# Masking a banded score product by contraction rows and 32-row corner products

### What is the reference?

```python
qh = q.reshape(Bsz, Tlen, N_HEAD, HEAD).transpose(0, 2, 1, 3)
kh = k.reshape(Bsz, Tlen, N_HEAD, HEAD).transpose(0, 2, 1, 3)
vh = v.reshape(Bsz, Tlen, N_HEAD, HEAD).transpose(0, 2, 1, 3)
scores = jnp.einsum('bhqd,bhkd->bhqk', qh, kh) * scale
dist = jnp.abs(idx[None, :] - idx[:, None])
scores = jnp.where(dist[None, None] > WINDOW, -jnp.inf, scores)
attn = jax.nn.softmax(scores, axis=-1)
y = jnp.einsum('bhqk,bhkd->bhqd', attn, vh)
...
x = x + jnp.tanh(g_xattn[0]) * _L0_xattn_ref(_layernorm(x, axis=-1), ctx_1024, ctx_1024, W_proj, b_proj)
x = x + jnp.tanh(g_ffn[0]) * _L0_ffn_ref(_layernorm(x, axis=-1), Wg, W1, W2, W3)
```

### Which lines change?

The score bank is no longer opened by a mask product over all its columns. Eight more contraction rows are added to the score product (99 rows become 107): KS gets, for each key, a one in the row of its block of 32 keys, modulo 8, and QS gets -1e30 in the three rows whose blocks are too far from the query's block. What is left are triangles in blocks of 32 by 32, at the two ends of the window. They are added afterwards by products of 32 identity columns each, which write 32 partitions: four products of 128 columns at an inner key tile, six of 64 columns at the first and last. In the maxima's pass the two mask products, for the two ends of the band, become one strided product for the inner query tiles. The rows of ones are no longer loaded at the start; 11 rows of KS and 8 of QS are loaded after the stacking of the first batch.

```diff
--- before.py
+++ after.py
@@ -43,7 +43,10 @@
 QUAD = 32
 BAND = QUAD + 2 * WINDOW
 PARTS = 6 * HD
-ROWS = PARTS + 3
+BLOCKS = 8
+ROWS = PARTS + 3 + BLOCKS
 GROUP = 4
 NG = H // GROUP
 
@@ -126,6 +129,20 @@
 
 
 
+def block_rows():
+    key, query = (np.arange(T // 2) // (QUAD // 2) % BLOCKS for _ in range(2))
+    r = np.arange(BLOCKS)[:, None]
+    keys = np.concatenate([np.ones((3, T // 2), bool), key[None, :] == r])
+    far = np.isin((r - query[None, :]) % BLOCKS, (3, 4, 5))
+    neg = int(np.float32(NEG).view(np.uint32)) >> 16
+    one = 0x3F80
+    k = np.where(keys, np.uint32(one << 16 | one), np.uint32(0)).view(np.int32)
+    q = np.where(far, np.uint32(neg << 16 | neg), np.uint32(0)).view(np.int32)
+    return (np.ascontiguousarray(np.tile(k, (1, B // 2 * H))), np.ascontiguousarray(np.tile(q, (1, B // 2 * H))))
 
 
 SCAN_UNIT = ((6, 7, 8, 9, 10, 11, 12, 13), (0, 1, 1, 2, 2, 3, 3, 4), (0, 1, 1, 2, 2, 3, 3, 4))
@@ -227,7 +244,7 @@
     return steps[v] if v < len(steps) else []
 
 
-def build(nc, x, ctx_in, ctx_t, g_xattn, g_ffn, wp, bp, wg, w1, w2, w3, cst, pad, ones, out, xs):
+def build(nc, x, ctx_in, ctx_t, g_xattn, g_ffn, wp, bp, wg, w1, w2, w3, cst, pad, krows, qrows, out, xs):
     steps = schedule()
 
     pm_use = {}
@@ -424,8 +441,6 @@
             sp.dma_start(CT[:, :, :], ctx_t[:, :, 0:T]).then_inc(ct_in[0], 16)
             sp.dma_start(CF[:, :], cst[:, :]).then_inc(const_in, 16)
             sp.dma_start(C[:, 0, :, :], ctx_in[0:T, :].rearrange("(t p) d -> p t d", p=P)).then_inc(ctx_in_ready[0], 16)
-            sp.dma_start(KS[PARTS:ROWS, :, :, :].rearrange("p a h t -> p (a h t)").bitcast(I32), ones
-                         ).then_inc(ones_in, 16)
             sp.dma_start(GT[:, 0:1], g_xattn.partition_broadcast(P)).then_inc(small_in, 16)
             sp.dma_start(GT[:, 1:2], g_ffn.partition_broadcast(P)).then_inc(small_in, 16)
             sp.dma_start(BT[:, :], bp.partition_broadcast(P)).then_inc(small_in, 16)
@@ -475,6 +490,10 @@
                         sp.dma_start(X[:, TPB:2 * TPB, :],
                                      x[T:2 * T, :].rearrange("(t p) d -> p t d", p=P)).then_inc(x_in[1], 16)
                     if side == 1 and b == 0:
+                        sp.dma_start(KS[PARTS:ROWS, :, :, :].rearrange("p a h t -> p (a h t)").bitcast(I32), krows
+                                     ).then_inc(ones_in, 16)
+                        sp.dma_start(QS[PARTS + 3:ROWS, :, :, :].rearrange("p a h t -> p (a h t)").bitcast(I32), qrows
+                                     ).then_inc(ones_in, 16)
                         sp.dma_start(C[:, 1, :, :], ctx_in[T:2 * T, :].rearrange(
                             "(t p) d -> p t d", p=P)).then_inc(ctx_in_ready[1], 16)
                         sp.dma_start(WP[:, :, :], wp).then_inc(w_in, 16)
@@ -487,7 +506,7 @@
                     sp.wait_ge(pm_free, pm_use[step])
                     if b >= 2:
                         sp.wait_ge(k_ready, 32 * (b - 1))
-                    sp.dma_start(QS[PARTS:ROWS, b % 2, :, :], MT[:, b % 2, :]).then_inc(mrow_in[b % 2], 16)
+                    sp.dma_start(QS[PARTS:PARTS + 3, b % 2, :, :], MT[:, b % 2, :]).then_inc(mrow_in[b % 2], 16)
                     if b == 0:
                         for e in range(E):
                             sp.dma_start(WRAW[:, e], w2[:, e].rearrange("p b i -> p (b i)")).then_inc(w_raw_in[e], 16)
@@ -1078,10 +1097,16 @@
                     if i >= 2:
                         pe.wait_ge(max_taken, i - 1)
                     s = PS[i % 2][:, 0:nh * BAND].rearrange("p (h c) -> p h c", h=nh)
-                    for n, (c0, c1) in enumerate(((0, left), (right, BAND))):
-                        nc.tensor.matmul(s[:, :, c0:c1], ident_b,
-                                         mask[:, c0:c1].unsqueeze(1).to_broadcast([P, nh, c1 - c0]),
-                                         start=(n == 0), stop=False, skip_group_check=True)
+                    if 0 < t < TPB - 1:
+                        ends = slice(0, BAND // QUAD, BAND // QUAD - 1)
+                        nc.tensor.matmul(s.rearrange("p h (a c) -> p h a c", c=QUAD)[:, :, ends, :], ident_b,
+                                         mask.rearrange("p (a c) -> p a c", c=QUAD)[:, ends, :].unsqueeze(1).to_broadcast(
+                                             [P, nh, 2, QUAD]), start=True, stop=False, skip_group_check=True)
+                    else:
+                        for n, (c0, c1) in enumerate(((0, left), (right, BAND))):
+                            nc.tensor.matmul(s[:, :, c0:c1], ident_b,
+                                             mask[:, c0:c1].unsqueeze(1).to_broadcast([P, nh, c1 - c0]),
+                                             start=(n == 0), stop=False, skip_group_check=True)
                     for h in range(nh):
                         for j in range(P // QUAD):
                             c0, c1, lo = keys_of(t, j)
@@ -1119,18 +1144,29 @@
                     if (v, pair) == (0, 0):
                         pe.wait_ge(mrow_in[b % 2], 16 * (b // 2 + 1))
                         if b == 0:
-                            pe.wait_ge(ones_in, 16)
+                            pe.wait_ge(ones_in, 32)
                     if n >= 1:
                         pe.wait_ge(exp_ready, 2 * n + pair - 1)
                     bank_ = PK[pair][:, 0:2 * w].rearrange("p (h q) -> p h q", h=2)
-                    nc.tensor.matmul(bank_, ident_b,
-                                     CB[:, C_MT + c0:C_MT + c0 + w].unsqueeze(1).to_broadcast([P, 2, w]),
-                                     start=True, stop=False, skip_group_check=True)
                     for h in range(2):
                         hh = GROUP * g + 2 * pair + h
-                        last = nc.tensor.matmul(bank_[:, h, :], KS[0:ROWS, b % 2, hh, kt * P:(kt + 1) * P],
-                                                QS[0:ROWS, b % 2, hh, lo:hi], start=False, stop=(h == 1),
-                                                skip_group_check=True)
+                        nc.tensor.matmul(bank_[:, h, :], KS[0:ROWS, b % 2, hh, kt * P:(kt + 1) * P],
+                                         QS[0:ROWS, b % 2, hh, lo:hi], start=(h == 0), stop=False,
+                                         skip_group_check=True)
+                    blocks = bank_.rearrange("p h (a c) -> p h a c", c=QUAD)
+                    mask = CB[:, C_MT:C_MT + 2 * P].rearrange("p (a c) -> p a c", c=QUAD)
+                    for sides in ((slice(0, 8, 4),) if w == 2 * P else (slice(0, 4, 4), slice(4, 8, 4))):
+                        for j in range(P // QUAD):
+                            at = slice(sides.start + j, sides.stop, 4)
+                            first = at.start - c0 // QUAD
+                            if not c0 <= QUAD * at.start < c0 + w:
+                                continue
+                            n = len(range(at.start, at.stop, 4))
+                            last = nc.tensor.matmul(blocks[QUAD * j:QUAD * (j + 1), :, first:first + 4 * n - 3:4, :],
+                                                    ident_b[:, QUAD * j:QUAD * (j + 1)],
+                                                    mask[:, at, :].unsqueeze(1).to_broadcast([P, 2, n, QUAD]), start=False,
+                                                    stop=True, skip_group_check=True)
                     last.then_inc(k_ready, 1)
                 elif kind == "pv":
                     b, v = step[1:]
@@ -1291,6 +1327,7 @@
         return np.ascontiguousarray(np.moveaxis(w, -2, 0))
 
     cst, pad = constants()
+    krows, qrows = block_rows()
     arrays = {
         "x": np.ascontiguousarray(a["x"].reshape(NTOK, D)),
         "ctx_in": np.ascontiguousarray(a["ctx_1024"].reshape(NTOK, D)),
@@ -1307,7 +1344,8 @@
         "w3": rows(a["L0_ffn_W3"], FB),
         "cst": cst,
         "pad": pad,
-        "ones": np.full((3, B // 2 * H * T // 2), 0x3F803F80, np.int32),
+        "krows": krows,
+        "qrows": qrows,
     }
     nc = _bacc.Bacc("TRN2", target_bir_lowering=False, num_devices=1)
     args = {k: nc.dram_tensor(k, v.shape, mybir.dt.from_np(v.dtype), kind="ExternalInput").ap()
```

### What does the profiler show before the change?

How to read it: one execution, slowest core, us unless ns; L and a number is a source line. 1 busy time by engine, 2 the same in 40 slices (tenths; PEclk the granted TensorE clock), 3 DMA queues, 4 the chain that set the end, 5 groups by cost and what they waited for, 6 DMA issues and landing times.

```text
span 477.2 us, 9829 instructions
## 1 busy us (share of the span) xinstructions
PE 382.7 (80%) x3300; PEld 206.2 (43%) x3301; DVE 301.9 (63%) x698; ACT 188.2 (39%) x321; POOL 130.6 (27%) x103
## 2 busy tenths in 40 slices
PE   0649768996888897988978951399999999999980
PEld 0324335544555354644635531145555555555540
DVE  3648826899686887773688788735554455555440
ACT  1100023482244452533778563034444444444430
POOL 2221002000120431006030735302435334333352
PEclk9978768998899598987977876589999999999997
DMA  6995984389930391106114891548999889888762
GB/s 202 216 273 136 195 315 165 97 272 260 317 123 1 101 279 24 46 2 221 51 44 110 247 393 51 152 77 124 134 155 143 137 136 137 134 135 136 114 107 33
DMA packets 97066, 71.56 MB, mean 150 GB/s; under 512 B 71471, under 2 KB 82927, under 8 KB 97007
## 3 DMA queue, kind: packets, MB, share of 16 engines
q1 hardware_dynamic: 83106, 59.04, 50.0%
q0 software_dynamic: 7728, 11.44, 13.0%
q10 hardware_dynamic: 6192, 0.57, 1.1%
HBM read 30.42 MB, written 13.42 MB: 92 GB/s over the span
## 4 chain that ended last, share of the span: by engine, by line
PE 62%; DVE 21%; DMA 7%; issue 4%; POOL 2%; ACT 1%; POOLq 1%; SPq 0%; DVEq 0%; ACTq 0%
PE PT L1216 11%; PE PS L1216 10%; PE PK L1126 5%; PE PS L1089 5%; PE PY L1147 4%; PE PK L1131 4%; PE PY L1227 3%; DVE MX L810 3%; PE PM L1227 3%; DVE MXW L875 3%; PE PS L1082 3%; DMA QS<-PART 2%; PE PM L1157 2%; PE PM L1189 2%; PE PY L1229 2%
## 5 line engine op out<-in xcount | busy, mean ns | idle before, releaser
L641 ACT ACTIVATE PR<-PK 128x384 f32<-128x384 f32 (+1 forms) x128 | 65.7, 542 | 88.2 <-PE PK L1131 87.3
L601 POOL DMA_INDIRECT out<-PR,XG x39 | 60.7, 1557 | 108.0 <-DMA out<-PR,XG 68.0
L810 DVE TENSOR_REDUCE MX<-PS 128x3 f32<-128x480 f32 (+1 forms) x96 | 56.2, 599 | 34.3 <-PE PS L1089 33.3
L1126 PE MATMUL PK<-CB 128*128 128x384 bf16 (+1 forms) x128 | 51.6, 403 | 5.6 <-DMA QS<-MT 4.7
L587 POOL DMA_INDIRECT xs<-XR,POS x32 | 36.5, 1141 | 59.5 <-DVE XR L975 47.2
L1131 PE MATMUL PK<-QS,KS 99*128 99x192 bf16 (+1 forms) x256 | 51.7, 287 | 0.0
L691 ACT ACTIVATE VA<-VA 128x512 f16<-128x512 f32 x39 | 24.6, 630 | 57.5 <-DVE VA L1000 57.5
L1003 DVE TENSOR_TENSOR VA<-VA 128x512 f16<-128x512 f32 x39 | 27.0, 692 | 27.2 <-ACT VA L691 27.2
L1082 PE MATMUL PS<-CB 128*128 128x96 bf16 (+3 forms) x192 | 27.0, 225 | 21.1 <-DVE MX L810 10.1
L1147 PE MATMUL PY<-PR,VA 128*32 128x192 f32 (+1 forms) x512 | 41.9, 398 | 0.1
L1089 PE MATMUL PS<-KS,QS 96*32 96x160 bf16 (+2 forms) x1024 | 38.2, 246 | 0.0
(11 more groups left out here) (197 smaller groups left out, 641.2 us busy)
## 6 DMA issues: line engine op xcount, KB each, us to landing
W1S<-w SPq DMA_DIRECT2D x27, 512.0 KB, 7.4
KS<-PART SPq DMA_DIRECT2D x24, 256.0 KB, 6.2
QS<-PART SPq DMA_DIRECT2D x24, 256.0 KB, 8.2
C<-w SPq DMA_DIRECT2D x8, 512.0 KB, 7.0
VA<-w SPq DMA_DIRECT2D x5, 512.0 KB, 9.7
X<-x SPq DMA_DIRECT2D x4, 512.0 KB, 9.8
W1S<-ctx_t SPq DMA_DIRECT2D x4, 512.0 KB, 6.4
C<-ctx_in SPq DMA_DIRECT2D x4, 512.0 KB, 10.1
```

What stands on the lines that cost most here:

```text
L601: pool.indirect_dma_start(out[:, :], bass.IndirectOffsetOnAxis(XG[:, j, 0:1].bitcast(U32), 0), YO[:, j % 4, :], None, compute_op=ALU.add). ...
L641: nc.scalar.activation(PR[:, n % P_BUFS, 2 * pair:2 * pair + 2, 0:w], PK[pair][:, 0:2 * w].rearrange("p (h q) -> p h q", h=2), ACT.Exp).th ...
L810: nc.vector.tensor_reduce(MX[:, b % 2, t, h0:h0 + nh], PS[i % 2][:, 0:nh * BAND].rearrange("p (h c) -> p h c", h=nh), AX.X, ALU.max).then_ ...
L1126: nc.tensor.matmul(bank_, ident_b, CB[:, C_MT + c0:C_MT + c0 + w].unsqueeze(1).to_broadcast([P, 2, w]), start=True, stop=False, skip_group ...
```

### How long did it take before?

| what | value |
|---|---|
| time, median of 3 (lowest, highest) | 481.48 us (481.1, 484.95) |
| profiled execution: its own time, its span | 479.07 us, 477.2 us |
| granted TensorE clock over the span | 0.886 |
| PE, DVE, ACT, POOL busy over the span | 80%, 63%, 39%, 27% |
| PE busy, clock in 80 to 120 us | 35.14 of 40 us, 0.94 |
| PE busy, clock in 160 to 200 us | 35.57 of 40 us, 0.87 |
| DMA busy share, rate in 40 to 80 us | 0.79, 236 GB/s |
| the score mask product (L1126) | 128 of them, 51.6 us busy, 403 ns mean |
| the mask products of the maxima (L1082) | 192 of them, 27.0 us busy, 225 ns mean |

### What did the forecast say?

The prediction took TensorE to bound the kernel between 60 and 260 us, VectorE behind it. Scores save nothing, the maxima 3 us, the load costs 1.5 us: about 1.5 us less, 480.0 us, range 474.0 to 486.0.

### Did it help?

The kernel now needs 2.5% more time.

| | before | after |
|---|---|---|
| time, median of 4 | 481.29 us (480.93 to 484.95) | 495.89 us (490.68 to 501.38) |
| ratio | 1 | 1.025, 95% interval 1.015 to 1.035 |
| profiled execution: its own time, span | 479.07 us, 477.2 us | 490.68 us, 488.8 us |
| first bank of the maxima, start | 32.5 us | 37.4 us |
| first score product, start | 64.2 us | 71.1 us |

The change is slower. Ratios go by executions outside a slower state, in which one of the four after fell (501.38 us). The profiled execution after was its fastest, so the trace shows 11.6 us of the 14.6 us between the medians. They stand in two places: 7 us are there before the first score product, 5 us arise in the score stage, and behind it nothing more is added.

The account below looks back on a forecast made before the run.

Parts of the forecast that it names:

- TensorE bounds the score stage, VectorE is behind it: Between 60 and 260 us TensorE bounds the kernel, VectorE next; the band's mask product is 10.9% of the waits, 21.8 us.
- Scores: columns are traded for switches, nothing saved: Score banks: 128 wide mask products, some 24 us, go; narrow products and weight-load switches cost 23.4 us in their place.
- The change to a 128-wide product behind narrow ones: Score stage on TensorE: a 128-wide weight load can't hide behind narrow products and adds 0.10 us.
- The change back: Score stage on TensorE: going from 128-wide products back to 32-wide ones adds about 0.03 us.
- The forecast's total for the new mask products: Score banks: narrow products 11.8 us, plus 89 switches of 0.13 us, 23.4 us in all.
- Maxima: one product for two saves 3 us: Maxima's pass: one mask product for both ends saves 0.09 us in 48 of 96 banks, 4.3 us, of which 3 kept.
- The load: 1.5 us: At about 50 us, 0.6 MB of rows takes 2.6 us ahead of the maxima's row; 1.5 us is charged.
- The sum: Whole kernel: scores save nothing, maxima save 3 us, the load costs 1.5 us; net about 1.5 us less, 480.0 us.
- The strongest way to the other side: Slower case: narrow sets pay the switch at both ends, outer ones issue at 27 ns, load fully delays first score; 486 us.

### Why was the prediction wrong?

The forecast was 480.0 us (474 to 486), the measured time is 495.89.

**Main cause.** The score stage ran for a larger part at TensorE's lower clock once the wide mask products were exchanged for narrow ones. The granted clock of the stage fell from 0.87 to 0.82, which is some 75 us at 1.2 GHz in place of 53, and the stage grew from 202.1 to 207.2 us. The products themselves cost TensorE about the same as before. That is an estimate from the traces. What a product holds the engine for is the time from its start to the next one's, at most its own duration. The same product is priced at 2.4 GHz by the mean of those that ran at that level in the same trace; what was held above that is put down to the lower clock; the rest is idle time. In us, good to some 2 us, each for one profiled execution of the score stage:

| kernel | clock | products at 2.4 GHz | added by the lower clock | TensorE idle | stage |
|---|---|---|---|---|---|
| before | 0.87 | 154 | 20 | 28 | 202 |
| after | 0.82 | 155 | 26 | 26 | 207 |
| before, with the load of the rows | 0.89 | 154 | 18 | 29 | 201 |
| new masks, load of the rows left out | 0.73 | 155 | 44 | 24 | 224 |
| the same, narrow products ahead of the wide ones | 0.84 | 153 | 24 | 31 | 208 |
| the same, wide mask product put back as well | 0.89 | 178 | 18 | 23 | 219 |
| after, block rows loaded but not contracted | 0.83 | 155 | 27 | 27 | 208 |
| before, without the scores' mask product | 0.81 | 133 | 26 | 39 | 198 |

The change's stage is 5 us longer with 1 us more for its products, 6 us more for the lower clock and 2 us less idle. Without the load of the new rows it is plainest: 502.16 us, 24 us more lost to the clock than before. With the 128 wide mask products put back beside the narrow ones, TensorE had some 23 us more to do, and the time fell to 492.56 us. With the narrow products moved ahead of the wide ones, an inner pair of banks (a score bank and the bank of maxima behind it) took 0.80 us at the full clock, less than the 0.94 of the kernel before, and the kernel still took 491.57 us. In this set the stage's clock was 0.87 to 0.89 wherever the wide mask product ran, and 0.73 to 0.84 wherever it did not, also where nothing stood in its place.

**Second cause.** The load of the block rows. Alone it cost 5.6 us (486.34 against 480.75 us, ratio 1.016, interval 1.008 to 1.023): the wait for the stacked queries grew from 10.1 to 16.3 us, and the first score product began at 72.7 us, not at 64.2. In the change itself it began at 71.1 us; by place, these 7 us are the larger part of the 11.6 us that its trace shows. The load's share of the change's 14.6 us can't be given as a sum, since with the load the new masks took 492 to 496 us and without it 502 us. The masks weigh more: exchanged with the load in place they took the kernel from 486.3 to 495.9 us, without it from 480.8 to 502.2.

Point by point:

- *TensorE bounds the score stage, VectorE is behind it.* Right in part. With the scores' mask product left out and nothing in its place, some 21 to 24 us of TensorE time gone, the kernel took 475.79 us, 1.0% less: idle time rose by some 11 us, and the lower clock took some 6 us more. So only about a fifth of the TensorE time removed showed.
- *Scores: columns are traded for switches, nothing saved.* The direction held, and the size nearly. A score bank alone went from 0.45 to 0.48 us at inner tiles and from 0.34 to 0.43 at outer ones, where -0.02 and +0.08 were forecast. The change to a 128-wide product behind narrow ones was read rightly as 0.10 us. The change back was put at 0.03 us and took some 0.07: two score products of 256 columns hold the engine for 0.30 us in front of a narrow one, and 0.23 in front of a wide one. Taking two changes out of the pair saved 0.19 us. The Trainium skill, TensorEngine Tiling (Array Packing), section Key Properties, says that changing the tiling mode drains TensorE; the timelines agree, with about 0.1 us for each change. The forecast's total for the new mask products has a slip of 0.3 us: 64 x 0.07 + 64 x 0.11 is 11.5 and not 11.8, which changes nothing.
- *Maxima: one product for two saves 3 us.* This step failed. The 0.09 us above the 0.08 us of columns was taken to fall away with one of the two products. It fits the change to the 32-wide products behind them, and that change stays: the single product holds the engine for 0.18 us. Alone, this part took 482.1 us, ratio 1.002.
- *The load: 1.5 us.* Mis-sized and misplaced: 5.6 us alone. It was placed at about 50 us and charged where the first score waits for the maxima's row, and that wait stayed at 4.0 us. But the kernel issues the load at 22.2 us, and the cost stood there, in the stores that stack the queries. They had been issued ahead of the load, and still landed 5 us later (37.3 us, not 32.3).
- *The sum.* It multiplied counts by durations read at the full clock, and so held the clock as given. This is the main step that failed. With the maxima at nothing and the load at 5.6 us the sum would have come to some 487 us (480.0 + 3 + 4.1, an estimate), at the edge of the range; the 9 us from there to 495.89 have no term in it. The strongest way to the other side, 486 us, had switches and load in it but no clock.
- *Open ends.* Why the clock stays low under the narrow products isn't shown. In the kernel without the load it stayed at 1.2 GHz for 50 us on end in which TensorE was busy for 48, so waiting isn't the reason. The eight more contracted rows aren't either: loaded but not contracted, the kernel took 492.2 us, at the same ratio of 1.025. Nor is it the kind of products alone: that kernel has the same products as the one without the load, only later, and took 10 us less, its stage at 0.83 in place of 0.73. Adding wide work, adding the load and changing the order each brought the time to 491.6 to 492.6 us, so none of them can be named as what sets the clock. The order matters at the start of the stage: from 70 to 80 us the clock was 0.98 with the narrow products ahead, and 0.50 with them behind, also with the wide mask product put back.

### What carries over to other kernels?

Where the granted clock of a stage lies between its two levels, a wide product that is removed need not be worth its columns: here 24 us of TensorE time bought 4.75 us, as the clock fell and the waits grew. Leave the product out with nothing in its place first, read the stage's clock and idle time, and only then judge the replacement. Set narrow products beside other narrow ones, as each change of width costs about 0.1 us at the full clock. Before a load of long rows on few partitions is issued, look at who waits for the queue, also for what was issued ahead of it.

### What did the runs show of the hardware?

- More work made a kernel faster: with 128 wide products added it took 9.6 us less, and the clock in the stage was 0.89 and not 0.73. The added load of the rows, with no product more, also gave 10 us back and 0.83. The Trainium skill, TensorE: Matmul & The Clock Gate, section What's actually happening, has the clock at 1.2 or 2.4 GHz, throttled by default and released by activity. Stretches at 0.50 and 1.00 agree with the two levels. That the clock was lower in every kernel without the wide mask product fits the second half; the next point does not, if activity is read as busy time in the profile.
- TensorE can be busy in the profile's rows for 48 of 50 us and stay at 1.2 GHz throughout (200 to 250 us of the kernel with the new masks and without the load).
- A load of 11 rows and one of 8, each row 32 KB on one partition, delayed stores that the same queue had been given earlier: the wait for them went from 10.1 us to 15.7 us in the change and to 16.3 us with the load alone.
